# High parts before the weights' low halves in the first segment, and downs that fall behind ahead of exponentials placed in quiet slots

**Profiler page.** How to read it: one execution, slowest core, us unless ns; L and a number is a source line. 1 busy time by engine, 2 the same in 40 slices (tenths; PEclk the granted TensorE clock), 3 DMA queues, 4 the chain that set the end, 5 groups by cost and what they waited for, 6 DMA issues and landing times.

```text
span 2083.2 us, 29456 instructions
## 1 busy us (share of the span) xinstructions
PE 2058.8 (99%) x9588; PEld 941.1 (45%) x9588; DVE 1691.2 (81%) x2832; ACT 1410.5 (68%) x2466; POOL 635.5 (31%) x537
## 2 busy tenths in 40 slices
PE   8999999999999999999999999999999999999999
PEld 4444444444444444444444444444444444444444
DVE  8777787888788878887988788878888788887776
ACT  6766767666776676668666766686667666666665
POOL 6511123232323242433242324232433333431000
PEclk9999999999999999999999999999999999999999
DMA  7101244252524343424344344142533443641100
GB/s 210 23 13 21 53 97 84 68 108 53 107 74 93 83 87 92 103 66 92 90 88 90 79 102 106 34 86 75 118 76 83 116 97 84 134 83 36 21 11 16
DMA packets 198730, 163.98 MB, mean 79 GB/s; under 512 B 122160, under 2 KB 168880, under 8 KB 198576
## 3 DMA queue, kind: packets, MB, share of 16 engines
q1 hardware_dynamic: 173616, 124.35, 24.5%
q0 software_dynamic: 24960, 37.75, 10.8%
HBM read 94.70 MB, written 25.69 MB: 58 GB/s over the span
## 4 chain that ended last, share of the span: by engine, by line
PE 87%; DVE 5%; ACT 4%; issue 3%; POOL 1%; ACTq 0%; POOLq 0%; DVEq 0%
PE bank L564 10%; PE bank L551 9%; PE bank L553 9%; PE bank L577 9%; PE bank L552 9%; PE bank L579 9%; PE bank L578 9%; PE bank L566 9%; PE bank L565 9%; DVE bank L853 2%; DVE h_lo L859 1%; ACT silu_sb L666 1%; PE bank L636 1%; ACT h_hi L673 1%; ACT L666 0%
## 5 line engine op out<-in xcount | busy, mean ns | idle before, releaser
L666 ACT ACTIVATE silu_sb<-bank,scal 128x512 f32<-128x512 f32 x1024 | 704.3, 688 | 571.6 <-PE bank L553 567.7
L853 DVE SCALAR_TENSOR_TENSOR bank<-silu_sb,scal,bank 128x512 f32<-128x512 f32 x992 | 743.9, 750 | 371.2 <-ACT silu_sb L666 361.4
L859 DVE TENSOR_TENSOR h_lo<-bank,h_hi 128x512 f16<-128x512 f32 x992 | 678.2, 684 | 0.1
L673 ACT ACTIVATE h_hi<-bank 128x512 f16<-128x512 f32 x992 | 588.5, 593 | 6.4 <-DVE bank L853 4.9
L564 PE MATMUL bank<-xn,wu_hi 128*128 128x512 f16 x1024 | 388.8, 380 | 11.6 <-DVE h_lo L859 9.2
L577 PE MATMUL bank<-h_hi,wd_lo 128*128 128x512 f16 x1024 | 388.4, 379 | 1.5 <-DVE wd_lo L841 1.3
L551 PE MATMUL bank<-xn,wg_hi 128*128 128x512 f16 x1024 | 388.2, 379 | 0.8 <-DVE wg_lo L841 0.7
L565 PE MATMUL bank<-xn,wu_hi 128*128 128x512 f16 x1024 | 388.4, 379 | 0.0
L566 PE MATMUL bank<-xn,wu_lo 128*128 128x512 f16 x1024 | 388.4, 379 | 0.0
L552 PE MATMUL bank<-xn,wg_hi 128*128 128x512 f16 x1024 | 388.3, 379 | 0.0
L553 PE MATMUL bank<-xn,wg_lo 128*128 128x512 f16 x1024 | 388.3, 379 | 0.0
(11 more groups left out here) (128 smaller groups left out, 1342.4 us busy)
## 6 DMA issues: line engine op xcount, KB each, us to landing
arena<-rep_scratch SPq DMA_DIRECT2D x128, 512.0 KB, 7.0
arena<-arena POOLq DMA_DIRECT2D x56, 512.0 KB, 4.6
turn_scratch<-turn_sb SPq DMA_DIRECT2D x128, 64.0 KB, 1.9
x_tok<-turn_scratch POOLq DMA_DIRECT2D x32, 256.0 KB, 5.6
rep_scratch<-arena SPq DMA_DIRECT2D x16, 512.0 KB, 2.7
x_tok<-in_L_attn_x SPq DMA_DIRECT2D x16, 256.0 KB, 5.3
term_scratch<-arena SPq DMA_DIRECT2D x8, 512.0 KB, 3.4
arena<-term_scratch SPq DMA_DIRECT2D x8, 512.0 KB, 3.7
```

What stands on the lines that cost most here:

```text
L666: act.activation(silu_sb[:, n % 3, :], gate_ps[n % NG][:, :], ACT.Silu, scale=unscale[G[group(n)]]).then_inc(sem("silu"), 1)
L673: act.activation(h_hi[:, n % NH, :], up_ps[n % NUP][:, :] if n >= NC else h_sb(n), ACT.Copy).then_inc(sem("h_hi"), 1)
L853: dve.scalar_tensor_tensor(up_ps[n % NUP][:, :] if n >= NC else h_sb(n), silu_sb[:, n % 3, :], (h_scale if n >= NC else h_first)[group(n)] ...
L859: dve.tensor_tensor(h_lo[:, n % NH, :], up_ps[n % NUP][:, :], h_hi[:, n % NH, :], ALU.subtract).then_inc(sem("h_lo"), 1)
```

**Timings so far.**

- three runs: 2084.63, 2085.11, 2085.51 us (median 2085.11)
- profiled execution: 2084.94 us
- its span, first to last instruction: 2083.2 us
- PE, DVE, ACT, POOL busy: 99%, 81%, 68%, 31% of the span
- chain that ended last: PE 87%, DVE 5%, ACT 4%, issue 3%
- granted TensorE clock: 0.999 of full speed over the span

**Reference program.**

```python
x = x + 0.5 * ffn(layernorm(x))      # sum over 8 experts of (silu(x@Wg) * (x@Wu)) @ Wd, 512 wide each
x = x + attention(layernorm(x))      # linear attention, 16 heads of 8, running sums over the rows
x = x + 0.5 * ffn(layernorm(x))
# attention, for each row t and head:  S += phi(k_t) v_t^T;  z += phi(k_t);  out_t = phi(q_t) S / (phi(q_t) z + eps)
# phi(a) = elu(a) + 1;  the result goes through Wo and gets a bias
```

**Patch.**

- **First segment.** Gates, ups and downs wait for the high half of a weight first and for its low half only ahead of the matmul that reads it; a down does its low matmul last, in all segments. At the start the high matmuls of the first three gates stand ahead of the three low ones, and at the first unit of the second group (unit 8) the high matmuls of units 8 to 10 stand ahead of gate 8's low one. ACT now writes the scaled raw weights where POOL makes the low half, and POOL only subtracts. The low half of the first expert's down weights moves from DVE to POOL. The first block's transposes go to bank 6, so that the first spread waits for nothing in bank 7.
- **Exponentials.** `OWED` says how many downs PE is behind in the slots around an exp: 1 to 4 in t - 3 to t, one in t + 1, and one ahead in t + 2 to t + 5. So slot t + 1 has four downs, t + 2 three, t + 6 none. An exp's slot must have no other ACT work from t - 2 on, at most EXP_LOAD = 800 columns of DVE work in t - 3 to t, and no segment's end near it.
- **Rounds.** PACE goes; a round's k_v is planned in the same three POOL slots as the q_state before it. att_out is planned one slot later behind the last num_add, the Wo matmul one more.
- **Turns.** A block's first projection is planned one slot later, and each transpose of the attention weights one slot further behind the work of the one before.
- **The end.** Evacuation, transposes, addition and store of the last block are done in two halves, in two banks.

The diff, cut to its core:

```diff
+OWED = {-3: 1, -2: 2, -1: 3, 0: 4, 1: 1, 2: -1, 3: -1, 4: -1, 5: -1}
+EXP_LOAD = 800
...
-    VECTOR_LOW.update({("d", 0): 2, ("g", 2): 6, ("u", 2): 6, ("d", 2): 11})
+    VECTOR_LOW.update({("g", 2): 6, ("u", 2): 6, ("d", 2): 11})
...
-        t = take(t + 2, "watt_T", i)
+        t = take(t + 3, "watt_T", i)
...
-            t = take(t + 3, "proj_k", a)
+            t = take(t + 4, "proj_k", a)
...
-        while (t - LAG + 4) % NC < 8 or any(load[t + k] or act_at[t + k] for k in range(1, 4)):
+
+        while (any((t + k - LAG) % NC == 0 for k in range(-4, 8))
+               or any(load[t + k] for k in range(1, 4)) or any(act_at[t + k] for k in range(-2, 4))
+               or sum(load[t + k] for k in OWED if k <= 0) > EXP_LOAD):
             t += 1
         act_at[t].append(("exp", b))
-        load.update({t + k: SPARE for k in range(1, 4)})
+        load.update({t + k: SPARE for k in range(-1, 4)})
...
-            v = gpsimd(max(v, begin + PACE * d), "k_v", r, 2)
-
-            if d > 1:
-                pool_at[v - 2].append(("num_add", r - 1))
-            sp_at[max(v - 6, stored)].append(("k_rep", r))
-            sp_at[max(v - 6, stored)].append(("q_rep", r))
             for j in range(BB):
                 v = vector(v, "kv_scan", BB * r + j, 2 * T + 64, True)
-            v = gpsimd(v, "q_state", r, 2)
+
+            if (r + 1) % D:
+                v = gpsimd(v, "q_state", r, 3)
+                pool_at[v - 3].append(("k_v", r + 1))
+                if r % D:
+                    pool_at[v - 3].append(("num_add", r))
+                sp_at[max(v - 9, stored)] += [("k_rep", r + 1), ("q_rep", r + 1)]
+            else:
+                v = gpsimd(v, "q_state", r, 2)
         pool_at[v + 1].append(("num_add", r))
-        u = v + 4
+        u = v + 5
...
-            t = take(t + 1, "wo", a, "att_resid")
+            t = take(t + 2, "wo", a, "att_resid")
...
-    down_in = defaultdict(list)
-    later = {}
-    for n in range(NU):
-        later[n + LAG] = n + LAG + (n % NC == 0 or n == NU_A)
+    owed = defaultdict(int)
     for t in exp_at:
-        later.update({t - 3: t + 1, t - 2: t + 1, t - 1: t + 2, t: t + 2})
-    for n in range(NU):
-        down_in[max(later[n + LAG], max(down_in, default=0))].append(n)
+        owed.update({t + k: n for k, n in OWED.items()})
+    down_in, made = defaultdict(list), 0
+    for t in range(LAG, LAST):
+        while made < min(NU, t - LAG + 1 - owed[t]) and not (t == made + LAG and (made % NC == 0 or made == NU_A)):
+            down_in[t].append(made)
+            made += 1
...
-    turns = [("norm_T", 0), ("spread", 0)]
+    turns = [("spread", 0)]
...
+                        else:
+                            for half in range(2):
+                                sp.wait_ge(sem("resid_last"), half + 1)
...
-                    pe.wait_ge(low_of("g", c // SL), low_count("g", c // SL))
+                    pe.wait_ge(sem("wg_hi"), c // SL + 1)
...
-                pe.matmul(bank[:, :], wg_lo[:, cols(c, P)], xn_hi[:, i, :], start=False, stop=True).then_inc(sem("gate"), 1)
+
+            def gate_low(n):
+                s, c = divmod(n, NC)
+                if s == 0 and c % SL == 0:
+                    pe.wait_ge(low_of("g", c // SL), low_count("g", c // SL))
+                pe.matmul(gate_ps[n % NG][:, :], wg_lo[:, cols(c, P)], xn_hi[:, s % NX, :], start=False, stop=True
+                          ).then_inc(sem("gate"), 1)
...
-                pe.matmul(down_ps[:, :], wd_lo[:, cols(c, P)], h_hi[:, i, :], start=first, stop=False)
-                pe.matmul(down_ps[:, :], wd_hi[:, cols(c, P)], h_hi[:, i, :], start=False, stop=False)
-                pe.matmul(down_ps[:, :], wd_hi[:, cols(c, P)], h_lo[:, i, :], start=False, stop=last
+                pe.matmul(down_ps[:, :], wd_hi[:, cols(c, P)], h_hi[:, i, :], start=first, stop=False)
+                pe.matmul(down_ps[:, :], wd_hi[:, cols(c, P)], h_lo[:, i, :], start=False, stop=False)
+                if s == 0 and c % SL == 0:
+                    pe.wait_ge(low_of("d", c // SL), low_count("d", c // SL))
+                pe.matmul(down_ps[:, :], wd_lo[:, cols(c, P)], h_hi[:, i, :], start=False, stop=last
                           ).then_inc(sem("down"), 1)
...
             for n in range(NG):
-                gate(n)
+                gate_high(n)
+            for n in range(NG):
+                gate_low(n)
...
+
+                for k in range(NG if n == NU_A else NU_A + NG <= n < NU or NG <= n < NU_A):
+                    gate_high(n + k)
                 if NG <= n < NU:
-                    gate(n)
+                    gate_low(n)
...
+                if not by_vector(w, x):
+                    act.activation(raw[:, cols(x, FF)], raw[:, cols(x, FF)], ACT.Copy, scale=scale[of[late]]
+                                   ).then_inc(sem(f"w{w}_scaled"), 1)
...
+                    for half in range(2):
+                        act.activation(down_sb[:, cols(half, T // 2)], down_ps[:, cols(half, T // 2)], ACT.Copy,
+                                       scale=out_scale[2]).then_inc(sem("down_evac"), 1)
...
-                pool.wait_ge(sem(f"w{w}_hi"), x + 1)
-                scaled = raw[:, cols(x, FF)]
-                pool.tensor_scalar(scaled, scaled, scale[of[x >= X // NP]], None, ALU.mult).then_inc(sem("w_scaled"), 1)
...
+                pool.wait_ge(sem(f"w{w}_scaled"), low_count(w, x))
+                pool.tensor_tensor(lo[:, cols(x, FF)], raw[:, cols(x, FF)], hi[:, cols(x, FF)], ALU.subtract
```

More of the change, by code:

```diff
@@ L183, in macaron_program @@
         else:
-            t = take(NC * NS + LAG + 1, "out_T", NS, "resid") + 2
+            t = take(NC * NS + LAG + 1, "out_T", NS, "resid")
         if f == 2:
@@ L240, in att_rounds @@
         recip += 6
-        for d in range(D):
-            r = b * D + d
-            v = gpsimd(max(v, begin + PACE * d), "k_v", r, 2)
-            if d > 1:
-                pool_at[v - 2].append(("num_add", r - 1))
-            sp_at[max(v - 6, stored)].append(("k_rep", r))
-            sp_at[max(v - 6, stored)].append(("q_rep", r))
+        v = gpsimd(v, "k_v", b * D, 2)
+        sp_at[max(v - 6, stored)] += [("k_rep", b * D), ("q_rep", b * D)]
+        for r in range(b * D, (b + 1) * D):
             for j in range(BB):
                 v = vector(v, "kv_scan", BB * r + j, 2 * T + 64, True)
-            v = gpsimd(v, "q_state", r, 2)
+            if (r + 1) % D:
[6 more added lines that the diff above has]
+                v = gpsimd(v, "q_state", r, 2)
         pool_at[v + 1].append(("num_add", r))
-        u = v + 4
+        u = v + 5
         t = max(u, recip)
@@ L536, in norm_T, with gate_high @@
                 for t in range(TT):
-                    made = pe.transpose(misc_ps[:, cols(t, P)], xn_tok[:, 0, cols(t, P)], ident[:, :])
+                    made = pe.transpose(down_ps[:, cols(t, P)], xn_tok[:, 0, cols(t, P)], ident[:, :])
                 made.then_inc(sem("norm_T"), 1)
-            def gate(n):
+            def gate_high(n):
                 s, c = divmod(n, NC)
@@ L558, in up @@
                 if s == 0 and c % SL == 0:
[L559 removed]
+                    pe.wait_ge(sem("wu_hi"), c // SL + 1)
                 if n >= NC + NUP:
@@ L679, in down_evac @@
                 act.wait_ge(sem("out_scale"), min(e + 1, 3))
-                act.activation(down_sb[:, :], down_ps[:, :], ACT.Copy, scale=out_scale[min(e, 2)]).then_inc(sem("down_evac"), 1)
+                if e < NS:
+                    act.activation(down_sb[:, :], down_ps[:, :], ACT.Copy, scale=out_scale[min(e, 2)]).then_inc(sem("down_evac"), 1)
+                else:
+                    for half in range(2):
+                        act.activation(down_sb[:, cols(half, T // 2)], down_ps[:, cols(half, T // 2)], ACT.Copy,
+                                       scale=out_scale[2]).then_inc(sem("down_evac"), 1)
             act.wait_ge(sem("pool_half"), 1)
@@ L687, in _ @@
             act.wait_ge(sem("norm_T"), 1)
-            act.activation(xn_hi[:, 0, :], misc_ps[:, :], ACT.Copy).then_inc(sem("hi"), 1)
+            act.activation(xn_hi[:, 0, :], down_ps[:, :], ACT.Copy).then_inc(sem("hi"), 1)
             weight_high("g", wg_hi, raw_g, G, 0)
@@ L929, in _ @@
                     elif kind == "resid":
-                        blk = segs[-1][1]
-                        dve.wait_ge(sem("out_T"), 1)
-                        dve.tensor_tensor(x_flat(blk), misc_ps[:, :], x_flat(blk), ALU.add).then_inc(sem("resid_last"), 1)
+                        for half in range(2):
+                            x, bank = x_flat(segs[-1][1])[:, cols(half, T // 2)], (misc_ps, gate_ps[0])[half]
+                            dve.wait_ge(sem("out_T"), half + 1)
+                            dve.tensor_tensor(x, bank[:, cols(half, T // 2)], x, ALU.add).then_inc(sem("resid_last"), 1)
                     elif kind == "att_stats":
@@ L1020, in low @@
```

(7 more changed lines are left out.)

36 lines of the change are left out of this document (21 added, 15 removed).

**Predicted.** PE (TensorE) is busy 99% of the span, so time can only come from its waits. 9.7 - 0.5 + 2.0 + 0.9 + 1.4 + 1.3 + 0.3 = 15.1 us; 2084.94 - 15.1 = 2069.8 us, range 2065.7 to 2077.

**After the run.** The kernel now needs 0.7% less time.

The changed kernel takes 2070.64 us (median of four runs, 2070.55 to 2070.99), the kernel before 2084.87 (2084.61 to 2085.51) beside it: a ratio of 0.993, interval 0.9918 to 0.9943, 14.2 us less. The forecast was 2069.8 us, in a range of 2065.7 to 2077.0. The profiled execution took 2070.55 us with a span of 2068.8, 14.4 us less than the span of before.

The account below looks back on a forecast made before the run.

Parts of the forecast that it names:

- Exps: Around the eight exponentials: PE's 11.9 us of losses become about 2.2, so 9.7 us go (bounds 5.2 and 11.9).
- the sixth exp's scan: Ahead of the sixth exp: the planner still puts a scan into t-3, so 1.05 us of loss was left.
- the seventh down: After an exp: 4+3 downs instead of 2+4; the extra 0.65 us makes PE arrive at 8.42, without a wait.
- the half_tok part: At the second exp: the half_tok copy ahead of the block moves three slots earlier, taking 0.6 of a 1.28 us loss.
- rival 2: Ahead of the exps: losses stay, coming from ACT late behind a shift; 5.7 us stay, 2075.0 us; chance 0.10.
- Given back: Slots t+2 to t+6 of an exp: the borrowed down is repaid and PE meets DVE's work sooner; 0.5 us lost.
- Rival 1: At t+7 to t+9 after each exp: repaying the down makes PE wait; price 5.2 us, 2074.5 us; chance 0.12.
- First segment and wd_lo: First segment: a shorter DVE chain gains 2.0 us; two matmuls ahead of each of two wd_lo waits gain 0.9.
- four high matmuls (0.86 us) go ahead: Second weight group's first gates: high matmuls start once the high part is there; 0.86 of the 2.0 us gain.
- Single points: wo's transpose one slot later 1.4 us, wo matmul behind att_out 1.3 (0 to 1.3), split end 0.3 (-0.2 to 0.7).
- Rival 4: Attention rounds: packed POOL work delays DVE's scans; 0.4 us in each of 56 handovers is 22 us, 2092 us; chance 0.04.
- a wait that is not in the earlier trace rows: PE's wait list: any wait absent from the profile before would show the prediction wrong.

Follow-up runs that it names:

- experiment 2: The changed kernel with the old rule for the exp's slot and the new downs: 2082.77 us.
- experiment 1: The changed kernel with the downs around an exp as before (2 in slot t+1, 4 in t+2) and the new quiet slots kept: 2071.36 us.
- 5: The changed kernel with the old exp slots and the attention rounds paced as before, att_out and wo one slot earlier: 2081.05 us.
- experiment 4: The changed kernel with attention rounds paced as before (k_v not packed behind q_state), att_out and wo each one slot earlier: 2073.38 us.
- 9: The changed kernel with the extra down repaid in slot t+14 where no segment ends from t+6 to t+14, in t+6 elsewhere: 2069.34 us.
- experiment 6: The changed kernel with the gate's three matmuls together again, its wait for the low half ahead of them: 2070.31 us.
- experiment 12: The changed kernel with low halves made as before (POOL scales and subtracts, ACT's six copies out, first wd_lo on DVE): 2073.24 us.
- Experiment 11: The changed kernel with transposes of the attention's weights one slot closer (+2, not +3) and the end in one piece: 2073.25 us.
- 8: The changed kernel with slots t-3 to t+3 of an exp reserved, not t-1 to t+3: 2077.49 us.

**Why the prediction was right, step by step.**

**Exps: 9.7 forecast, 10.7 measured.** All 6.25 us behind the exps went, as said, and 1.29 ahead stayed. Of what was to stay, the sixth exp's scan is as the prediction had it (0.90 + 0.16 before; 0.65 + 0.16 now). These are DVE's scan and PE's up:

```profile
1187.61 1.21 DVE L1009 TENSOR_TENSOR_SCAN arena<-arena 128x512 f32<-128x512 f32 x1
```

```profile
1190.11 0.39 PE L586 MATMUL bank<-xn,wu_hi 128*128 128x512 f16 x1 [0.65 <-DVE h_lo L902]
```

The shares do not stand. I let the seventh down remove most of what lay behind an exp and gave the slots the half_tok part, as if the two added up. They cover the same waits: of the 12.02 us, the new downs in the old slots leave 7.07 (experiment 2; 4.3 us of the gain lie behind an exp), the quiet slots with the old downs leave 3.73 (experiment 1). Each is worth less once the other is there: taken back alone, the slots cost 5.8 us around the exps in experiment 2 and 5.7 in 5 against 4 (without the segment's end), the downs 1.3 in all (experiment 1). That rival 2 failed follows from experiment 2: with the old slots the waits ahead are back. Its price was also too high: 2.2 of its 5.7 us were still in the forecast, which makes it 2073.3, not 2075.0.

**Given back: 0.5 forecast, 1.25 measured.** Rival 1's mechanism is real but small: three waits of 0.42 us, 24.4 us behind the first, fifth and sixth exp, not 8 to 15 us. Experiments 1 and 9 remove them. At these three exps phi, stats, aggr and shift stand in neighbouring slots, then the first z scan. These make 1.26 us, and the wait at 903 another 1.15; other waits of before went. The wait at 903 is POOL's doing. These are DVE, POOL and PE there; the scaling takes 0.22 us elsewhere:

```profile
899.87 1.24 DVE L1019 TENSOR_SCALAR den_all<-den_all 128x128 f32<-128x128 f32 x1
```

```profile
898.53 2.50 POOL L1120 TENSOR_TENSOR arena<-arena 128x512 f32<-128x512 f32 x2
```

```profile
903.33 0.39 PE L586 MATMUL bank<-xn,wu_hi 128*128 128x512 f16 x1 [0.99 <-DVE h_lo L902]
```

**First segment and wd_lo: 2.0 + 0.9 forecast, 1.9 measured** (0.77 + 1.15). Each mark was met: third spread at 28.05 (forecast 28.0), high part at 30.80 (30.7), silu at 32.05 (32.0), third pair at 32.77 (32.7), first gate at 31.58. ACT's two rows:

```profile
30.80 0.72 ACT L694 ACTIVATE wg_hi<-arena,scal 128x512 f16<-128x512 f32 x1 [1.49 <-DVE scal L864]
...
32.05 0.67 ACT L704 ACTIVATE silu_sb<-bank,scal 128x512 f32<-128x512 f32 x1
```

The failed step is "four high matmuls (0.86 us) go ahead": they win 0.56 us locally and nothing in the end, since the spread at 40.39 still waits for DVE's maxima (experiment 6). I had DVE as the bound only up to the second group. Behind the segment's start the gain comes from the new split of the low halves (experiment 12). Most of it was in no term: in the kernel before, PE stood still 2.12 us and then ran seven matmuls at about half speed, 1.5 us more (granted clock 0.57 between 30 and 34 us, in the window row of before); behind the 1.85 us of the changed kernel the clock stays at 1.00.

```profile
30.00:34.00 4.00, 3.90 (x12) 1.27 (x10) 3.72 (x10) 2.39 (x4) 3.01 (x3) 0.57 1.19 291
```

The 0.9 for wd_lo was too much as well. Its two waits (0.87 and 0.77 us from start to start) are gone, but a down now waits 0.56 at 43.86 for ACT to empty the bank, and one at 72.76 waits 0.88 for POOL's h_lo where it lost 0.38. No run puts the order of the down's matmuls back alone. (POOL has five multiplications fewer, not six: the sixth new copy of ACT is for the low half that came from DVE.)

**Single points: 1.4 + 1.3 + 0.3 forecast, 1.35 + 1.04 + 0.57 measured.** Experiment 11 brings the first and the last back. The wo wait of 1.31 is gone (0.27 is lost at another wo matmul, at 883), but experiment 4, with att_out and wo a slot earlier, has no such wait either. So which edit removed it is open. At the end (ACT, PE, DVE, SP) both halves of the evacuation take 0.84 us where one piece took 0.69; the transposes start 0.62 us behind its start (0.74 before), and the first half's store leaves while the second is added:

```profile
2064.48 0.84 ACT L722 ACTIVATE down_sb<-bank,scal 128x256 f32<-128x256 f32 x2 [1.78 <-PE bank L607]
2065.10 0.71 PE L650 MATMUL bank<-ident,down_sb 128*128 128x128 f32 x4 [0.66 <-ACT down_sb L722]
2065.55 0.76 DVE L976 TENSOR_TENSOR x_tok<-bank,x_tok 128x256 f32<-128x256 f32 x2 [2.12 <-PE bank L650]
2066.00 0.91 SPq L530 DMA_DIRECT2D out<-x_tok  x2
```

By the prediction's estimate from the Trainium skill (ScalarE: Activation LUTs, What ACT_TABLE_LOAD costs) the whole end was to gain about 0.2; the measurement, 0.57, decides.

**Rounds: nothing forecast.** Experiment 4 shows that packing was worth about 3 us in this order. That overlaps with the exps' term (two scans stand ahead of an exp again without it), so the terms measured one by one do not add up to the whole. Rival 4 did not happen in the changed kernel, but experiments 2 and 8 show its mechanism one planner's move away.

**The signs.** All that were to show the forecast came, but so did one that was to show it wrong, a wait that is not in the earlier trace rows. The list has three: an up for the product h (arena, 1.1 us), a gate for wg_hi (0.9) and a down for ACT's down_sb (0.4), all in the first segment. They stand where PE waited for wu_lo, wg_lo and wd_lo before (1.5, 0.7 and 1.3 us). So that sign was drawn too sharply: work that is moved leaves PE to wait for what comes next, and only the size tells. That the total came within 0.9 us of the forecast is in part luck: the exps and the end gave 1.3 us more than forecast, the first segment with wd_lo, the wo matmul and what was given back 2.0 less.

**What to carry to other kernels.**

Two cures for the same wait must be priced together: here quiet slots alone won 8.3 of 12.0 us, more downs alone 5.0, both 10.7. Winning time ahead of a point that another engine's chain sets wins nothing there. Before reordering, list which short operations of one engine can come to stand beside long ones of the other, since the order that decides it is changed by every edit.
